# Second up product in its own bank before the last down product; last two batches interleaved and the last one rearranged

## The edit

Both parts of `ffn_up` are issued ahead of `down(b, 8)`, the second into `MB[2]`, which waits for `cb_sb` of the previous batch's third combine in place of `out_sb`; DVE takes both parts at the end of an iteration, ahead of `finish`. In `last_experts` the mix, the turn, the attention, the routing and the logits of batch 7 are put among the experts of batch 6, with banks of their own and a second `x3` tile, and the orders of ACT, DVE and POOL follow. The experts of batch 7 get functions of their own (`final_experts`, `final_moe`, `final_route`, `weigh_even`), in which POOL weighs the even chunks and DVE the odd ones. `turn_bank`, `attend_bank`, `route_bank` and `logit_bank` replace the fixed banks where the cut lines read or write them.

```diff
@@ -238,11 +239,35 @@
         def up_banks(b):
+            return A if last_batch(b) else (F[0], MB[2])
+        def ffn_banks(b):
             return A if last_batch(b) else F
-        def ffn_banks(b):
-
-            return A if last_batch(b) else F
+        def mix_bank(b):
+            return O[:, 0, :] if last_batch(b) else MB[0]
+        def turn_bank(b):
+            return A[1] if last_batch(b) else MB[1]
+        def attend_bank(b):
+            return A[0] if last_batch(b) else MB[2]
+        def route_bank(b):
+            return A[1] if last_batch(b) else MB[0]
+        def logit_bank(b):
+            return A[0] if last_batch(b) else MB[1]
+        def x3_of(b):
+            return x3_last if last_batch(b) else x3
         def scale_bank(b):
...
@@ -498,7 +523,7 @@
                     .then_inc(sem["parts"], 1)
             def residual2(b):
-                have(pool, "l3_xn", b)
+                have(pool, "x2", b) if last_batch(b) else have(pool, "l3_xn", b)
                 have(pool, "x3", b - 1)
                 pool.tensor_tensor(x2res[:, :, :], x2[:, :, :], bo1[:, None, :].broadcast_to([P, T, P]), ALU.add)\
                     .then_inc(sem["x2res"], 1)
...
@@ -506,11 +531,21 @@
             def weigh(b, nxt2, last=None):
                 for c in range(EC):
-                    if last is not None and c == 5:
+                    if last is not None and c == 4:
+                        residual2(last)
                         norm("l3", last)
-                        residual2(last)
+                    if last is not None and c == 6:
+                        norm("l4", last)
                     if nxt2 and c == 3:
                         norm("l1", b + 3)
+                    have(pool, "m_b", b, c)
+                    have(pool, "cb_sb", b, c // 2)
+                    pool.tensor_tensor(inter[:, c, :], inter[:, c, :], cbs[:, c % 4, :], ALU.mult)\
+                        .then_inc(sem["m_c"], 1)
+            def weigh_even(b):
+                for c in range(0, EC, 2):
                     have(pool, "m_b", b, c)
                     have(pool, "cb_sb", b, c // 2)
                     pool.tensor_tensor(inter[:, c, :], inter[:, c, :], cbs[:, c % 4, :], ALU.mult)\
...
@@ -571,7 +606,7 @@
                 iteration(t)
             iteration(B - 2, nxt2=False)
             iteration(B - 1, nxt=False, nxt2=False)
-            iteration(B, stage1=False, nxt=False, nxt2=False)
+            weigh_even(B - 1)
         @block.scalar
...
@@ -675,7 +710,11 @@
                 have(act, "cb_ps", b, k)
-                have(act, "m_c", b, 2 * k - 3) if k >= 2 else have(act, "m_c", b - 1)
+                if k >= 2 and last_batch(b):
+                    have(act, "m_c", b, k - 2)
+                    act.wait_ge(s_odd, k - 1)
+                else:
+                    have(act, "m_c", b, 2 * k - 3) if k >= 2 else have(act, "m_c", b - 1)
                 nc.scalar.activation(cbs[:, 2 * (k % 2):2 * (k % 2) + 2, :].rearrange("p c s -> p (c s)"), CB[k % 2], ACT.Copy)\
                     .then_inc(sem["cb_sb"], 1)
...
@@ -698,24 +737,35 @@
             def last_moe(b, n):
                 experts(b, 0)
                 ffn_in(n)
-                experts(b, 1)
                 ffn_mid(n, 0)
                 ffn_mid(n, 1)
+                experts(b, 1)
+                ffn_tanh(n, 0)
                 experts(b, 2)
-                ffn_tanh(n, 0)
                 ffn_tanh(n, 1)
-                experts(b, 3)
-                experts(b, 4)
+                for c in range(3, 7):
+                    experts(b, c)
+                ffn_out(n)
                 turned(b)
-                experts(b, 5)
-                ffn_out(n)
+                for k in range(3):
+                    weights(b, k)
+                experts(b, 7)
+                attend(n)
+                weights(b, 3)
+                experts(b, 8)
+                tokens4(n)
+                logits(n)
+            def final_moe(b):
+                for c in range(7):
+                    experts(b, c)
+                turned(b)
                 weights(b, 0)
                 weights(b, 1)
-                experts(b, 6)
+                experts(b, 7)
                 weights(b, 2)
-                experts(b, 7)
+                experts(b, 8)
                 weights(b, 3)
-                experts(b, 8)
             nc.scalar.preload_act_table_set("exp_and_others")
             load(act, "queries", [(Wq, "Wq")])
...
@@ -975,7 +1025,7 @@
                 elif last_batch(b):
                     have(pe, "q1b_sb", b)
                 else:
-                    have(pe, "out_sb", b - 1)
+                    have(pe, "cb_sb", b - 1, 2)
                 for i in range(2):
                     c = 2 * f + i
                     last = pe.matmul(up_banks(b)[f][:, S * i:S * i + S], w1q[:, P * c:P * c + P], q1T[:, :],
...
@@ -1037,21 +1087,22 @@
                 if first == 0:
                     have(pe, "p_sb", b)
-                    have(pe, "m_b", b - 1)
+                    have(pe, "x1", b) if last_batch(b) else have(pe, "m_b", b - 1)
+                bank = mix_bank(b)
                 for c in range(first, last):
-                    pe.matmul(MB[0][:, 0:P], Wq[:, c, :], Z[:, c, :], start=(c == 0), stop=False)
+                    pe.matmul(bank[:, 0:P], Wq[:, c, :], Z[:, c, :], start=(c == 0), stop=False)
                 if last == C1:
                     if isinstance(b, int) and b == 0:
                         pe.wait_ge(s_fixr, 3)
-                    pe.matmul(MB[0][:, 0:P], usum[:, :], bown[:, b, :], start=False, stop=False)
-                    pe.matmul(MB[0][:, 0:P], arow[:, :], pown[:, b, :], start=False, stop=True).then_inc(sem["m_ps"], 1)
+                    pe.matmul(bank[:, 0:P], usum[:, :], bown[:, b, :], start=False, stop=False)
+                    pe.matmul(bank[:, 0:P], arow[:, :], pown[:, b, :], start=False, stop=True).then_inc(sem["m_ps"], 1)
             def turn3(b):
                 have(pe, "l3_xn", b)
                 have(pe, "q1b_sb", b)
                 have(pe, "qk_sb", b + 2) if not isinstance(b, int) or b < B - 2 else None
                 for t in range(T):
-                    last = pe.transpose(MB[1][:, P * t:P * t + P], xn["l3"][:, t, :], ident[:, :])
+                    last = pe.transpose(turn_bank(b)[:, P * t:P * t + P], xn["l3"][:, t, :], ident[:, :])
                 last.then_inc(sem["x3T_ps"], 1)
             def attend(b):
...
@@ -1099,6 +1152,7 @@
                     have(pe, "cT_sb", b)
                 elif k == 1:
                     have(pe, "x1", b + 1) if not isinstance(b, int) or b < B - 1 else None
+                    have(pe, "m_sb", B - 1) if isinstance(b, int) and b == B - 2 else None
                 else:
                     have(pe, "cb_sb", b, k - 2)
                 for i in range(2):
...
@@ -1106,17 +1160,19 @@
                                      cT[:, :], start=True, stop=True)
                 last.then_inc(sem["cb_ps"], 1)
-            def down(b, c):
-
-                if c < EC:
+            def down(b, c, end=MC - 1):
+                if c < EC and last_batch(b):
+                    pe.wait_ge(s_odd, c // 2 + 1) if c % 2 else have(pe, "m_c", b, c // 2)
+                elif c < EC:
                     have(pe, "m_c", b, c)
                 else:
                     have(pe, "m_b", b)
                 for t in range(T):
                     last = pe.matmul(Y[:, P * t:P * t + P], inter[:, c, P * t:P * t + P], md[:, c, :],
-                                     start=(c == 0 and t == 0), stop=(c == MC - 1), skip_group_check=True)
-                if c == MC - 1:
+                                     start=(c == 0 and t == 0), stop=(c == end), skip_group_check=True)
+                if c == end:
                     last.then_inc(sem["y_ps"], 1)
             def experts(b, rows, up):
...
@@ -1160,36 +1216,65 @@
                 down(b, 7)
                 if up is not None:
                     ffn_up(up, 0)
+                    ffn_up(up, 1)
                 down(b, 8)
             def last_experts(b, n):
                 gate_up(b, 0)
+                mix(n, 0, 4)
                 ffn_in(n)
-                gate_up(b, 1)
+                mix(n, 4, 5)
                 ffn_up(n, 0)
                 ffn_up(n, 1)
+                gate_up(b, 1)
                 gate_up(b, 2)
                 gate_up(b, 3)
+                mix(n, 5, C1)
                 gate_up(b, 4)
+                gate_up(b, 5)
                 ffn_turn(n)
+                gate_up(b, 6)
+                ffn_scale(n)
                 turn_weights(b)
-                gate_up(b, 5)
-                ffn_scale(n)
                 combine(b, 0)
                 combine(b, 1)
-                gate_up(b, 6)
+                ffn_down(n)
                 down(b, 0)
-                ffn_down(n)
                 combine(b, 2)
                 down(b, 1)
                 gate_up(b, 7)
                 down(b, 2)
```

(110 more changed lines are left out.)

## The computation

```python
x = x + L0_xattn(layernorm(x), ctx)   # sliding-window softmax attention, 16 heads of 8
x = x + L0_ffn(layernorm(x))          # 8-bit rounded tokens, ternary weights:
                                      #   128 -> 512, convolution of 3 along the tokens, silu, 512 -> 128
x = x + L1_xattn(layernorm(x), ctx)   # 16 heads of 64, scores without softmax
x = x + L1_ffn(layernorm(x))          # mixture of experts:
def L1_ffn(x):
    logits = x @ gate_kernel                       # 16 experts in 4 groups
    combine = topk_weights(sigmoid(logits), 2 groups, 4 experts) * 2.5
    inter = silu(x @ w_gate[e]) * (x @ w_up[e])    # 64 wide for each expert
    y = sum_e combine[e] * (inter @ w_down[e])
    return y + (silu(x @ sw_gate) * (x @ sw_up)) @ sw_down
```

## Baseline

| what | value |
|---|---|
| median of 3 runs | 410.12 us (409.16 to 411.27) |
| profiled execution, its own time | 410.43 us |
| its span in the trace | 408.7 us |
| PE busy | 352.3 us (86%) |
| DVE busy | 307.9 us (75%) |
| ACT busy | 194.8 us (48%) |
| POOL busy | 117.9 us (29%) |
| POOL's `inter` times `cbs` (line 516) | 64 times, mean 737 ns |
| DVE's `gate_by_up` (line 1648), out of `M` banks | 48 times, mean 413 ns |
| mean granted clock of PE | 0.942 |
| granted clock, 352 to 366, 366 to 388, 388 to 397, 397 to 408.7 us | 0.83, 0.81, 0.78, 1.00 |

### Profiler output for the unedited kernel

One profiled execution on the slowest core, in us unless ns is written; L12 is line 12 of the kernel. 1 busy time (PEld: TensorE's weight loads), 2 busy tenths in 40 slices (PEclk: granted clock), 3 DMA queues, 4 the chain that ended last, 5 costly groups with the idle time before them and its releaser, 6 DMA issues.

```text
span 408.7 us, 14328 instructions
## 1 busy us (share of the span) xinstructions
PE 352.3 (86%) x5508; PEld 271.3 (66%) x5508; DVE 307.9 (75%) x1033; ACT 194.8 (48%) x400; POOL 117.9 (29%) x188
## 2 busy tenths in 40 slices
PE   2968998899989998899989998999899988659686
PEld 1836665676767677767776686768666866547566
DVE  6826859968987797779886988698877787796262
ACT  5504513743484357534764367435843564523023
POOL 3701613231522160324133322315221502107105
PEclk9965696999999999999999999999999999968889
DMA  6662155131013100410032001210140000000000
GB/s 195 191 140 87 36 114 188 41 90 40 2 32 108 46 2 21 116 42 0 14 86 64 13 14 55 71 39 1 39 112 1 0 18 2 2 1 0 14 0 14
DMA packets 21851, 20.95 MB, mean 51 GB/s; under 512 B 4408, under 2 KB 19000, under 8 KB 21816
## 3 DMA queue, kind: packets, MB, share of 16 engines
q1 hardware_dynamic: 20920, 17.56, 15.6%
q10 hardware_dynamic: 896, 2.92, 2.6%
HBM read 16.09 MB, written 4.24 MB: 50 GB/s over the span
## 4 chain that ended last, share of the span: by engine, by line
PE 42%; DVE 32%; issue 11%; ACT 5%; DVEq 3%; DMA 3%; POOL 2%; ACTq 0%; SPq 0%; POOLq 0%
PE F L1117 7%; DVE hc L1502 3%; PE A L899 3%; DVE hc L1506 3%; PE M L1085 2%; PE F L1085 2%; PE M L1086 2%; DVE am L1519 2%; DVE l_xn_s L1408 2%; PE F L1086 2%; PE M L944 2%; PE F L1027 2%; PE F L1032 2%; DVE hs L1495 1%; DVEq L1589 1%
## 5 line engine op out<-in xcount | busy, mean ns | idle before, releaser
L516 POOL TENSOR_TENSOR inter<-inter,cbs 128x256 f32<-128x256 f32 x64 | 45.7, 737 | 92.2 <-ACT cbs L679 88.8
L1117 PE MATMUL F<-md_s,inter 128*128 128x128 f32 x288 | 44.6, 284 | 1.3 <-POOL inter L516 1.3
L1433 DVE TENSOR_REDUCE mx<-A 128x4 f32<-128x384 f32 x64 | 35.0, 550 | 11.7 <-PE A L899 11.7
L1117 PEld LDWEIGHTS F<-md_s,inter 128*128 128x128 f32 x288 | 38.4, 192 | 6.7 <-POOL inter L516 4.7
L604 ACT ACTIVATE PT<-A 128x512 f32<-128x512 f32 x64 | 34.4, 590 | 8.1 <-PE A L925 7.4
L672 ACT ACTIVATE ga<-M 128x256 f32<-128x256 f32 x48 | 18.2, 382 | 35.5 <-PE M L1086 35.5
L1085 PE MATMUL M<-x4T,mg_s 128*128 128x256 f32 x96 | 32.8, 424 | 1.1 <-DVE inter L1648 1.1
L479 POOL TENSOR_TENSOR l_ve_s<-l_mv_s,eps 128x2 f32<-128x2 f32 x32 | 6.3, 196 | 93.7 <-DVE l_mv_s L1403 93.7
L493 POOL TENSOR_TENSOR rem<-qk,parts_s 128x512 f32<-128x512 f32 x8 | 9.3, 1162 | 78.1 <-ACT qk L590 78.1
L1408 DVE TENSOR_SCALAR l_xn_s<-x_s,l_mv_s,l_rs_s 128x128 f32<-128x128 f32 x64 | 25.9, 446 | 6.2 <-POOL l_rs_s L482 6.1
L1086 PE MATMUL M<-x4T,mu_s 128*128 128x256 f32 x96 | 29.9, 394 | 0.0
(11 more groups left out here) (272 smaller groups left out, 874.7 us busy)
## 6 DMA issues: line engine op xcount, KB each, us to landing
Q<-qd SPq DMA_DIRECT2D x48, 64.0 KB, 2.7
K<-kd SPq DMA_DIRECT2D x38, 80.0 KB, 2.7
qd<-parts_s SPq DMA_DIRECT2D x24, 64.0 KB, 1.5
kd<-parts_s SPq DMA_DIRECT2D x24, 64.0 KB, 1.6
x_s<-in_x SPq DMA_DIRECT2D x8, 128.0 KB, 2.2
ctxT_s<-in_ctxT SPq DMA_DIRECT2D x8, 128.0 KB, 2.2
ctxn<-in_ctx SPq DMA_DIRECT2D x8, 128.0 KB, 2.2
ctx_all<-in_ctxT SPq DMA_DIRECT2D x1, 1024.0 KB, 7.7
```

The lines of the kernel that those rows point to most:

```text
L516: pool.tensor_tensor(inter[:, c, :], inter[:, c, :], cbs[:, c % 4, :], ALU.mult)\
L1117: last = pe.matmul(Y[:, P * t:P * t + P], inter[:, c, P * t:P * t + P], md[:, c, :], start=(c == 0 and t == 0), stop=(c == MC - 1), skip_g ...
L1433: v.tensor_reduce(mx[:, HG * hg:HG * hg + HG, t], A[(k + 1) % 2][:, 0:HG * KT] .rearrange("p (h c) -> p h c", c=KT), AX.X, ALU.max).then_i ...
```

## Timing with the edit

The edit saved 2.5% of the run time.

The changed kernel takes 399.37 us (median of 4 runs, 398.24 to 400.92) against 409.64 us for the kernel before, run again beside it (408.42 to 411.27): a ratio of 0.975, 95% interval 0.970 to 0.980. The profiled execution took 399.75 us with a span of 398.0 us, 10.7 us less than the span before.

What follows compares the result with a forecast made beforehand. It took the kernel to be bound by chains across the engines, at the loop's batch boundaries and the program's end. Sum: 410.1 - 2.8 (loop) - 6.5 (logits of batch 7) - 1.3 (last experts) = 399.5 us, range 396 to 404.5.

Steps and rivals of the forecast that it cites:

- The loop: Batch boundaries: the wait for the second up product and its handover go, some 0.4 us at each of seven, 2.8 us.
- Batch 6's weights come 2.5 us later: End: two row maxima, two more gate products and the copy of M stand ahead of batch 6's weights, about 2.5 us.
- 13 us from there to the logits of batch 7: End: combine, four POOL products, norms and attention take about 13 us after batch 6's weights; logits at about 381, 6.5 us less.
- What gives those 6 us: End: batch 7's mix, attention and norm move from behind the down products into waits of batch 6's experts; 6.5 us less.
- The last experts: Last weights to last sum, 9.75 us: half of POOL's products to the vector engine, two gate/up pairs ahead; 1.3 us off.
- The way to slower: Batch 6: POOL-queued norms and longer routing cancel the overlap, with a lower clock; about 413 us; slower given 0.03.

Runs made afterwards that it cites:

- the loop part: Kernel before with only the second up product's own bank and the boundary order changed, end untouched: 405.77 us against 409.23 us, ratio 0.990.
- the end part: Changed kernel with the second product's bank and boundary order undone, leaving only the rearranged last two batches: 404.91 us against 409.23 us, ratio 0.989.

## Afterwards

### Why the prediction was right

The forecast was 399.5 us and the kernel takes 399.37 us. The main cause is the one forecast: waits between engines went, 3.6 us in the loop and 6.0 us at the end of the program, by the times from gate to gate and from batch 6's gate to the last sum (the gate is the first operation of a batch's routing). Each part was also measured alone: the loop part took 405.77 us and the end part 404.91 us, where the kernel before took 409.23 us. The closeness is partly luck. The loop gave more than forecast (3.6 for 2.8 us) and the end less (6.0 for 6.5 and 1.3 us). Another 1.1 us of the difference between the two traces lies ahead of anything that was changed, where PE's granted clock happened to be higher (0.80 for 0.61 from 38 to 50 us).

- **The loop: 0.4 us at each of seven boundaries, 2.8 us.** The mechanism was right and the size too small. One iteration takes 42.56 us in place of 43.12 us, so 0.56 us less, and the loop part alone measured a ratio of 0.990 (0.987 to 0.993). I counted the wait for the product and its handover; the trace has 0.49 us of idle time behind the sum of outputs, and the start intervals around it shrank by another 0.1 us. The sum did not fall into a wait, as I also wrote: it still takes 0.33 us between the takes and the convolution. And there are six such boundaries: at the first one no earlier output has to be summed, so the second product never waited there.
- **Batch 6's weights come 2.5 us later.** They came 1.8 us later (14.56 for 12.76 us from its gate), because DVE's wait for the up products also shrank, from 1.19 to 0.54 us, beside 2.3 us more of work (11.07 and 13.40 us busy in that stage).
- **13 us from there to the logits of batch 7, so 6.5 us less** (by its own numbers, 387.63 less 381, it is 6.6). It took 14.3 us. The estimate left out that DVE applies both norms while POOL weighs: each pair took 1.4 us in place of the 0.60 us without POOL, 1.6 us in all. With the smaller delay of the weights the logits still came 6.15 us earlier (29.04 in place of 35.19 us from batch 6's gate).
- **What gives those 6 us was named too narrowly.** I put it down to the mix, attention and norm of batch 7 leaving the place behind the down products. With the attention and norm put back alone the end was 1.9 us longer; with the mix put back as well, another 1.1 us. The other 3.0 us stay even then. With both put back, as in the changed kernel, the gate and up products of chunks 5 and 6 and the scale of the feed-forward part are done ahead of batch 6's weights. Before the change they stood behind them, those of chunk 5 and the scale ahead of the first combine, and all behind a wait of 4.05 us for the feed-forward part in which the granted clock fell: PE's pairs took 1.06 us from 366.6 to 371 us. So POOL's first weighing started 4.55 us after the weights before and 2.2 us after them with mix and attention put back. How much of these 2.4 us is the products themselves and how much the lower clock that they ran at was not tried. From 3.7 us after the weights on, the clock did not matter in the old order: with only the loop part changed it was back at 1.00 by then, in the kernel before only 6.3 us after them, and the down products ended 14.47 us after the weights in both.
- **The last experts: 1.3 us less.** This step failed: 9.75 us before and 9.80 us after, from the last weights to the last sum, at a granted clock of 1.00 in both; from batch 7's logits to the last sum it took 18.41 us before and 18.59 us after. PE's work behind the weights did shrink, from 9.0 to 7.9 us, but its waits grew from 0.5 to 1.8 us. Halving POOL's share slowed its products from 0.69 to 0.92 us apart, and PE issues the last combine behind the down products of chunks 2 and 3, so the last weighings start only 0.7 us before PE runs dry, and it waits 0.37 us for them; it had waited 0.72 us for the first weighing. With the old order of these experts the end took the same 47.63 us. There it was 0.86 us more behind the weights, with the clock at its lower level for some 3 us (in the kernel before the same order took 9.75 us without that), 1.16 us less ahead of them, and 0.31 us more ahead of the gate, with the same instructions but with the clock falling sooner (the first combine took 0.61 us in place of 0.39 us).
- **The way to slower** (norms in POOL's queue and the longer routing holding up batch 6, at a lower clock) is there in parts. The weights come 1.8 us later, the norms take longer beside POOL, and the granted clock is 0.76 from 362.5 to 376.8 us (0.81 in the 22.2 us that answer to it before). Together they cost less than what was hidden.

The stage view of the changed kernel, from the gate of batch 6 to its weights, to the logits of batch 7, to its weights and to the last sum (start and end, length, busy us and number of instructions of each engine, then the granted clock, the DMA share and GB/s):

```profile
347.70:362.50 14.80, 10.42 (x58) 7.79 (x58) 13.40 (x59) 6.65 (x16) 0.00 (x0) 1.00 0.00 1
362.50:376.80 14.30, 11.63 (x63) 9.35 (x63) 8.66 (x25) 4.20 (x9) 7.96 (x13) 0.76 0.01 1
376.80:385.70 8.90, 8.90 (x40) 7.95 (x40) 6.27 (x40) 2.50 (x7) 0.00 (x0) 0.81 0.05 15
385.70:395.40 9.70, 7.91 (x56) 6.54 (x54) 3.63 (x11) 3.70 (x8) 3.78 (x4) 1.00 0.00 1
```

The same four stages of the kernel before:

```profile
352.40:365.40 13.00, 7.14 (x34) 5.20 (x34) 11.07 (x51) 5.60 (x13) 0.00 (x0) 0.84 0.00 1
365.40:387.60 22.20, 17.38 (x102) 14.27 (x102) 11.07 (x34) 5.34 (x12) 8.78 (x13) 0.81 0.03 7
387.60:396.50 8.90, 7.17 (x24) 5.80 (x24) 5.59 (x38) 2.11 (x6) 0.00 (x0) 0.75 0.00 0
396.50:406.00 9.50, 9.01 (x62) 7.85 (x62) 2.31 (x6) 3.98 (x9) 5.56 (x8) 1.00 0.00 1
```

In the second stage PE has 63 matmul instructions in place of 102 and is busy for 11.6 us in place of 17.4 us. The first stage has 24 more and grew by only 1.8 us: they went into a stretch in which PE had stood idle for DVE's chain.

### What to carry to other kernels

Where an engine is idle because another one's chain is long, look for work that stands behind the chain's end and could fill that stretch; here 4.1 of the 6.0 us at the end stayed when the overlap of the second chain was taken back. Then look at what stands between the chain's end and its first user: with two products and a scaling taken out from there, the first weighing came 2.2 us after the weights in place of 4.55 us. A product that waits only for its bank should get another bank, and its consumer should come ahead of the instruction that freed the old one. Splitting an element-wise step between GpSimd and VectorE isn't a halving when both read two SBUF tiles: measure the step side by side first, and look whether the next engine can take the results any sooner.

### What the runs showed of the hardware

GpSimd and VectorE slow each other from both sides. Two VectorE norm applications of 128x128 took 1.41 us beside GpSimd's products and 0.60 us without, and GpSimd's products of 128x256 started 0.92 us apart beside VectorE's products and 0.69 us apart alone.

TensorE's clock fell without one long wait. In the kernel before it fell in a wait of 4.05 us. In the changed kernel it was 1.00 from 347.7 to 362.5 us and 0.50 from 364 to 370 us, and just ahead of the fall PE had two shorter waits with 0.71 us of work between them:

```profile
360.15 0.71 PE L1047 MATMUL A<-ident,s 128*128 128x128 f32 x4 [1.67 <-DVE s L1612]
362.53 0.31 PE L1146 MATMUL M<-identb,cparts 128*96 128x128 bf16 x2 [1.66 <-DVE cparts L1729]
```

With the attention put back the clock was 0.79 from batch 6's weights to batch 7's gate (18.1 us); with the mix taken out of the stage ahead as well, so that PE did less there (9.4 us busy in 14.5 us in place of 10.4 in 14.8 us), it was 0.89 (19.5 us). The wait right ahead doesn't decide alone: behind a wait of 1.83 us for batch 7's norm the clock fell to 0.50 in the changed kernel (378 to 380 us) and stayed at 1.00 in the run with the old order of the last experts. Which of the idle stretches decides was not settled.

The time of a whole execution goes with the mean granted clock. Of the kernel before, ten executions at 0.954 or more took 407.6 to 409.9 us, and five at 0.941 to 0.946 took 410.2 to 412.3 us. That is why medians of four executions decide less here than the stretches between two events.
